# Filler matmuls in the fold's matmul-free steps, and another order of three waits, in a recurrent kernel on eight cores

**Profiler page.** How to read it: one execution, slowest core, us unless ns; L and a number is a source line. 1 busy time by engine, 2 the same in 40 slices (tenths; PEclk the granted TensorE clock), 3 DMA queues, 4 the chain that set the end, 5 groups by cost and what they waited for, 6 DMA issues and landing times. The chain is left out here.

```text
span 1625.2 us, 88737 instructions; the slowest of 8 cores (1613.2 to 1625.2 us)
## 1 busy us (share of the span) xinstructions
PE 1517.2 (93%) x38497; PEld 1177.0 (72%) x38497; DVE 1098.6 (68%) x6552; ACT 558.6 (34%) x3179; POOL 85.4 (5%) x159
## 2 busy tenths in 40 slices
PE   5999998999999999999999999999999999999998
PEld 4887666666778777677767777777777776777777
DVE  3555666568777777878788877767666766666443
ACT  3444444332333332333323332333333333333222
POOL 0000000001100000101010110000000000000000
PEclk9999778689999999999999999999999999999999
DMA  9211333312200001111111110000000000000300
GB/s 283 77 49 49 95 99 108 94 38 68 75 20 4 3 8 29 48 37 41 35 43 33 42 50 23 4 4 4 4 4 4 4 4 4 4 4 3 157 1 14
DMA packets 20934, 67.78 MB, mean 42 GB/s; under 512 B 4928, under 2 KB 7744, under 8 KB 20032
## 3 DMA queue, kind: packets, MB, share of 16 engines
q0 software_dynamic: 9984, 31.47, 6.7%
q1 hardware_dynamic: 10560, 30.65, 5.8%
HBM read 55.29 MB, written 6.82 MB: 38 GB/s over the span
## 5 line engine op out<-in xcount | busy, mean ns | idle before, releaser
L431 PEld LDWEIGHTS bank<-h_parts,late 128*128 128x128 f16 x8192 | 434.2, 96 | 120.3 <-issue 120.3
L431 PE MATMUL bank<-h_parts,late 128*128 128x2 f16 x8192 | 479.3, 165 | 0.0
L434 PE MATMUL bank<-h_parts,late 128*128 128x4 f16 x8192 | 472.8, 165 | 0.0
L434 PEld LDWEIGHTS bank<-h_parts,late 128*128 128x128 f16 x8192 | 439.5, 96 | 0.1
L739 ACT ACTIVATE n_coef<-pre 128x4 f32<-128x4 f32 x512 | 107.0, 209 | 884.8 <-DVE pre L927 884.8
L416 PE MATMUL bank<-late,h_parts 128*2 128x256 f16 x8192 | 322.7, 278 | 77.0 <-DVE h_parts L948 71.5
L934 DVE STREAM_TRANSPOSE turn<-bank 128x128 f32<-128x128 f32 x512 | 162.1, 317 | 247.2 <-PE bank L423 232.1
L423 PE MATMUL bank<-late,h_parts 128*2 128x256 f16 x8192 | 326.1, 280 | 0.0
L416 PEld LDWEIGHTS bank<-late,h_parts 128*2 128x2 f16 x8192 | 151.2, 82 | 213.2 <-DVE h_parts L948 175.1
L423 PEld LDWEIGHTS bank<-late,h_parts 128*2 128x2 f16 x8192 | 197.6, 86 | 38.1 <-DVE h_parts L953 0.4
L948 DVE TENSOR_TENSOR_SCAN h_parts<-h_coef,h_arg 128x32 f16<-128x32 f32 x512 | 114.8, 224 | 142.4 <-ACT h_arg L743 142.4
(11 more groups left out here) (177 smaller groups left out, 1759.3 us busy)
## 6 DMA issues: line engine op xcount, KB each, us to landing
raw<-in_ffn POOLq DMA_DIRECT2D x96, 256.0 KB, 3.1
fold_in<-in_fold SPq DMA_DIRECT2D x16, 576.0 KB, 4.7
late<-tern_scratch SPq DMA_DIRECT2D x3, 2048.0 KB, 13.8
wqk_mem<-in_w_hh SPq DMA_DIRECT2D x4, 768.0 KB, 11.8
wvo_mem<-in_w_ih SPq DMA_DIRECT2D x4, 768.0 KB, 15.7
tern_scratch<-abs_out POOLq DMA_DIRECT2D x24, 128.0 KB, 2.1
tern_scratch<-tern_piece POOLq DMA_DIRECT2D x24, 128.0 KB, 2.1
w_rope_in<-in_w_rope SPq DMA_DIRECT2D x8, 192.0 KB, 4.9
```

The lines of the kernel that those rows point to most:

```text
L431: pe.matmul(n_terms[:, m, 1:5:2], w_low[:, c, RZ + m * P:RZ + m * P + P], h_parts[:, c, 6:7].to_broadcast([P, 2]), start=(m == 0 and c == ...
L434: mm = pe.matmul(n_terms[:, m, 1:5].rearrange("p (i s) -> p i s", i=2), w_high[:, c, RZ + m * P:RZ + m * P + P], h_parts[:, c, 4:6].unsque ...
```

**Timings so far.**

- time, median of 3: 1628.58 us (1628.46 to 1643.68)
- the profiled execution: 1626.77 us, its span 1625.2 us
- spans of the 8 cores: 1613.2 (core 6) to 1625.2 us (core 2, the one profiled)
- mean granted clock of the cores: 0.984 (core 6) to 0.970 (core 2)
- busy share of the span: PE 93%, VectorE 68%, ScalarE 34%, GpSimd 5%
- granted clock in the 40 slices: `9999778689999999999999999999999999999999`
- transpose of r (L934): 512 times, 317 ns each; idle before it 247.2 us, 232.1 of it in 331 waits for PE's L423

**Task.**

```python
def cell(h, x):
    gi = x @ W_ih + b_ih
    gh = h @ W_hh + b_hh                 # h: 512 values, W_hh: 512 x 1536
    i_r, i_z, i_n = jnp.split(gi, 3, axis=-1)
    h_r, h_z, h_n = jnp.split(gh, 3, axis=-1)
    r = jax.nn.sigmoid(i_r + h_r)
    z = jax.nn.sigmoid(i_z + h_z)
    n = jnp.tanh(i_n + r * h_n)
    h_new = (1.0 - z) * n + z * h
    return (h_new, h_new)
...
q = (_rmsnorm(x @ w_q_a, q_a_ln) @ w_q_b).reshape(b, s, H, DQ)
kv = (_rmsnorm(c_kv, kv_a_ln) @ w_kv_b).reshape(b, s, H, DN + DV)
...
x = x + attention(gru(cond_2048, x, ...), ...)
x = x + ffn(mix(x, ...), ...)
```

**Change tried.** The set `busy` no longer has all of the fold's 64 steps, but the first three of each head; so the fourth step of each head, 16 in all, gets the four filler matmuls and the wait ahead of them. And of the three waits ahead of the transpose of r, the one for the sums is now listed first.

```diff
-            busy = set(range(GI_STEP, GI_STEP + GC * (NT - 1))) | set(range(FOLD_STEP, FOLD_STEP + FOLD_PACE * NH))
+            busy = set(range(GI_STEP, GI_STEP + GC * (NT - 1)))
+            busy.update(FOLD_STEP + FOLD_PACE * head + k for head in range(NH) for k in range(3))
...
+                dve.wait_ge(rz_mm, t + 1)
                 dve.wait_ge(rz_put, t + 1)
                 dve.wait_ge(h_put, t + 1)
-                dve.wait_ge(rz_mm, t + 1)
                 dve.transpose(turn[:, 0, :, 1:33], rz_bank[:, 0:P]).then_inc(turned, 1)
```

**Outcome.** Faster: a run takes 1.7% less time than it did.

The changed kernel takes 1600.91 us (median of 4 runs, 1600.6 to 1601.69) against 1629.51 us for the kernel before, measured beside it. The ratio is 0.9827, with a 95% interval of 0.9808 to 0.9847: 1.7% faster, about 28 us. The profiled execution took 1600.96 us; its cores span 1593.4 to 1599.4 us, where those of before spanned 1613.2 to 1625.2 us.

What follows compares the result with a forecast made beforehand. The prediction took the kernel to be bound, where the change acts, by a serial recurrence of 512 steps through TensorE, VectorE and ScalarE. 1628.6 - 23 (fillers) - 3 (order of waits) gave about 1603 us, range 1588 to 1614.

Steps and rivals of the forecast that it cites:

- fillers there would bring it back: Fold's fourth steps, TensorE idle 0.81 us: fillers restore the clock; about 25 us if all dips go, 23 us taken.
- the order of waits: Ahead of VectorE's transpose: listing the sums' wait first saves at most 0.05 us in 331 steps, bound 17 us, 3 taken.
- the fillers would not push the sums back: Fold's 16 fourth steps: fillers begin once the transposes are done, inside the idle time, and should not delay the sums.
- The strongest counter-case: Waits before the transpose: new order adds some 0.08 us in 512 steps, 41 us; about 1657 us; slower by over 1%: 0.03.
- Its other half: In the fold, only half of the clock's loss returns; part of the about 1657 us case.

**Why the forecast was right.**

The main cause of the gain is that TensorE kept its full clock in the fold. The forecast said that the idle stretch of 0.8 us in the fold's fourth steps brings the clock down, that fillers there would bring it back, and that this is worth 23 us. Before, 63 steps started between 160 and 360 us on the slowest core, at a mean granted clock of 0.78, with parts at the lower of the two levels of 1.2 and 2.4 GHz; after, 73 did, at 1.00. In the low parts a group of 16 matmuls took 1.08 us, in the others 0.61 us. Ten steps of 2.75 us are about 27 us. With the fillers alone the kernel took 1608.3 us where the kernel before took 1630.9 us (ratio 0.9854, 0.9828 to 0.988), that is 24 us (20 to 28). With the order of waits alone the clock stayed at 0.80 on that core, and the ratio to the kernel before was 0.9948, a gain of 8 us (2 to 15). Nothing else of the fold was changed, neither its fp32 matmuls nor its loads, so what held the clock down was the missing work in the fourth steps. The fillers come with a wait for the transposes ahead of them, and the two were not tried apart. The Trainium skill says the same of the mechanism (page "TensorE: Matmul & The Clock Gate", section "What's actually happening"): a hardware block sets the clock by how busy the array has been of late. This trace agrees: the stage goes from 0.78 to 1.00 with 64 matmuls added to 38497.

That the fillers would not push the sums back held: they ran from 204.49 to 205.09 us, and the sums behind them started at 205.36 us, still released by VectorE.

On the order of waits the forecast had three statements. That listing the sums' wait first takes away part of the 0.15 us ahead of the transpose held: 0.05 us are left. That the n products, which the next scan also needs, leave next to nothing of it held too: the scan now starts 0.88 us behind the transpose instead of 0.79, and the step went from 2.75 to 2.73 or 2.74 us. With 8 of the 32 n products of each step left out, which ends them about 0.2 us earlier, the new order was worth 42 us (1551.2 us against 1593.7 us with the old one). So the wait's cost was real, and the products hid its removal. The size was probably a little low: 3 us were forecast, and on one chip the whole change and the fillers alone are 6 us apart between cores at equal clock (1595.5 and 1601.7 us) and 4 us by their medians; their ratios, 1 us apart, can't settle it.

The strongest counter-case, that the wait listed last is the free one and the new order costs 41 us, is refuted: the gap ahead of the transpose fell by 0.10 us. Its other half, that only part of the clock's loss returns, is refuted too: the clock is 1.00 in the fold on all eight cores.

**What to carry to other kernels.**

Where the granted clock of one stage is under that of its neighbours, count the steps that start in it at either level: that is the price. Then look in the timeline for the step with the long idle stretch, and fill it with matmuls that start when the stretch starts. List the wait that comes last first, but before counting on its saving look for the other input of the next instruction: here two chains ended within 0.05 us of each other. Shortening one by 0.10 us took 0.01 to 0.02 us off a step of 2.75 us; with the other one shortened as well, the step took 2.65 us, and all of it came through.

**What the runs showed of the hardware.**

VectorE's idle column doesn't show a short hold. After the change the scan L943 starts 0.09 us later behind the transpose than before, because it waits for the n products. VectorE waited for the sums in 301 of the 512 steps, yet the page books only 3.4 us of idle time ahead of the scan:

```profile
L943 DVE TENSOR_TENSOR_SCAN n_sum<-n_coef,bank 128x24 f32<-128x24 f32 x512 | 104.4, 204 | 3.4 <-PE bank L434 1.7
```

The instruction before it takes 0.17 us. But with 8 of the n products left out, so that they end early, the scan starts 0.08 us after that instruction's start (504.18 and 504.26 us); a hold of 0.09 us (562.94 and 563.11 us with the whole change) vanishes in that overlap. It is seen only from start to start.

The clock also fell in stretches that no change touched, in some executions and on some cores, and to another level. In a profiled run of the fillers alone, core 6 stood at 0.81 from 32 to 194 us, in every piece of it apart from the edges, with TensorE busy nearly all the time:

```profile
core 6: us, PE busy (x), PEclk, DMA share, GB/s
35.00:160.00 125.00, 124.72 (x2788) 0.81 0.22 67
```

```profile
80.57 0.70 PE L416 MATMUL bank<-late,h_parts 128*2 128x256 f16 x16
81.08 0.71 PE L423 MATMUL bank<-late,h_parts 128*2 128x256 f16 x16
```

A group of 16 matmuls took 0.70 us there, where it takes 0.61 us at full clock and 1.02 to 1.08 us in the dips of the fold. So this is neither of the two levels nor a mixture of them, and fillers could not lift it: there is hardly an idle stretch to fill. Four cores had such a stretch, each of about 162 us; their spans were 1614.1 to 1623.1 us, where the three cores with neither such a stretch nor a dip in the fold took 1599.3 to 1604.8 us. What starts such a stretch was not found.
